# The product of expert activations and combine weights, in plain float32 on half-width stationary tiles

### What does this kernel compute?

```
logits   = einsum('bnd,des->bnes', x_n, mu_n)
dispatch = softmax(logits, axis=1)                       # over tokens
combine  = softmax(logits.reshape(B, N, E*S), axis=-1)   # over slots
slot_in  = einsum('bnd,bnes->besd', x_ln, dispatch)
h        = gelu(einsum('besd,edh->besh', slot_in, W1) + b1)
slot_out = einsum('besh,ehd->besd', h, W2) + b2
out      = einsum('bsd,bns->bnd', slot_out, combine)
x        = x + tanh(g_ffn) * out
```

### Which lines change?

`Q_step` multiplies the unsplit GELU output (`hid`, 64 stationary columns) and the unsplit transposed combine weights (`cT`) as float32, one product per expert. The first expert of a pair writes partitions 0 to 63, the second 64 to 127. The zero-padded `h_hi` and `h_lo`, their fill and their two splits go; the transposed weights are copied once instead of split, by ScalarE for even pairs and by VectorE for odd ones.

```diff
-        cT_hi = sb("cT_hi", [P, 4, 2, N], F32R)
-        cT_lo = sb("cT_lo", [P, 4, 2, N], F32R)
+        cT = sb("cT", [P, 4, 2, N])
-        h_hi = sb("h_hi", [P, NG, 4, H], F32R)
-        h_lo = sb("h_lo", [P, NG, 4, H], F32R)
...
-                    for tile in (h_hi, h_lo):
-                        pool.memset(as_f32(tile[:, :, :, :]), 0.0).then_inc(pl_hzero, 1)
...
-            def h_hi_step(b, q):
-                ac.wait_ge(ac_gelu, nth(b, 2, q))
-                ac.wait_ge(pe_Q, nth(b, NCH, -1))
-                if is_first(b):
-                    ac.wait_ge(pl_hzero, 2)
-                ac.activation(h_hi[:, 4 * q:4 * q + 4, 0:4:3, :],
-                              hid[:, q, :].rearrange("p (j t h) -> p j t h", t=2, h=H), ACT.Copy).then_inc(ac_h, 1)
...
-                ac.activation(cT_hi[:, g % 4, :, :].rearrange("p j n -> p (j n)"), used(T3_BANK[g % 4]),
+                ac.activation(cT[:, g % 4, :, :].rearrange("p j n -> p (j n)"), used(T3_BANK[g % 4]),
                               ACT.Copy).then_inc(ac_cT, 1)
...
-            def hidden_lo(b, q):
-                dv.wait_ge(ac_h, nth(b, 2, q))
-                split_lo(h_lo[:, 4 * q:4 * q + 4, 0:4:3, :], hid[:, q, :].rearrange("p (j t h) -> p j t h", t=2, h=H),
-                         h_hi[:, 4 * q:4 * q + 4, 0:4:3, :]).then_inc(dv_hlo, 1)
...
             def cT_step(b, g):
-                dv.wait_ge(ac_cT, nth(b, NG, g))
-                split_lo(cT_lo[:, g % 4, :, :].rearrange("p j n -> p (j n)"), used(T3_BANK[g % 4]),
-                         cT_hi[:, g % 4, :, :].rearrange("p j n -> p (j n)")).then_inc(dv_cT, 1)
+                dv.wait_ge(pe_T3, nth(b, NG, g))
+                dv.wait_ge(pe_Q, nth(b, NCH, g // 2 - 2) if g >= 4 else nth(b, NCH, -1))
+                dv.tensor_copy(cT[:, g % 4, :, :].rearrange("p j n -> p (j n)"),
+                               used(T3_BANK[g % 4])).then_inc(dv_cT, 1)
...
             def Q_step(b, c):
 
-                pe.wait_ge(ac_h, nth(b, 2, c // 2))
-                pe.wait_ge(dv_hlo, nth(b, 2, c // 2))
-                pe.wait_ge(dv_cT, nth(b, NG, 2 * c + 1))
+                pe.wait_ge(ac_gelu, nth(b, 2, c // 2))
+                cT_wait(b, 2 * c)
+                cT_wait(b, 2 * c + 1)
                 if c >= 2:
                     pe.wait_ge(dv_Q, nth(b, NCH, c - 2))
                 for i in range(2):
                     p = 2 * c + i
                     for t in range(2):
-                        lhs = [w[:, p, 2 * t:2 * t + 2, :].rearrange("p a h -> p (a h)") for w in (h_hi, h_lo)]
-                        last = mm_split(bank[c % 2][:, i * N:(i + 1) * N], lhs,
-                                        (cT_hi[:, p % 4, t, :], cT_lo[:, p % 4, t, :]), t == 0, t == 1)
+                        e = (2 * p + t) % 8
+                        last = mm(bank[c % 2][t * H:(t + 1) * H, i * N:(i + 1) * N],
+                                  hid[:, c // 2, e * H:(e + 1) * H], cT[:, p % 4, t, :], True, True)
                 last.then_inc(pe_Q, 1)
```

More of the change, by code:

```diff
@@ L167, in flamingo_kernel @@
         stored = sem("stored")
-        (pl_zero, pl_ident, pl_const, pl_scale, pl_w1, pl_w2, pl_mu_r, pl_diag, pl_mu, pl_rstd1, pl_hb, pl_hzero, pl_rstd2,
+        (pl_zero, pl_ident, pl_const, pl_scale, pl_w1, pl_w2, pl_mu_r, pl_diag, pl_mu, pl_rstd1, pl_hb, pl_rstd2,
          pl_rn) = map(sem, ("pl_zero", "pl_ident", "pl_const", "pl_scale", "pl_w1", "pl_w2", "pl_mu_r", "pl_diag", "pl_mu", "pl_rstd1",
-                            "pl_hb", "pl_hzero", "pl_rstd2", "pl_rn"))
+                            "pl_hb", "pl_rstd2", "pl_rn"))
         (pe_ctxT, pe_mu_ss, pe_mu_bc, pe_hT, pe_u, pe_y, pe_xT, pe_L, pe_T1, pe_T2, pe_G, pe_h, pe_T3, pe_Q, pe_sT,
@@ L174, in flamingo_kernel @@
         (ac_warm, ac_b2, ac_w1, ac_w2, ac_ctx, ac_tg, ac_sq, ac_mu, ac_var1, ac_hT, ac_silu, ac_act, ac_var2, ac_ssq, ac_xT, ac_exp1,
-         ac_disp, ac_G, ac_exp2, ac_gelu, ac_h, ac_cT, ac_Q, ac_sT) = map(
+         ac_disp, ac_G, ac_exp2, ac_gelu, ac_cT, ac_Q, ac_sT) = map(
             sem, ("ac_warm", "ac_b2", "ac_w1", "ac_w2", "ac_ctx", "ac_tg", "ac_sq", "ac_mu", "ac_var1", "ac_hT", "ac_silu", "ac_act", "ac_var2",
-                  "ac_ssq", "ac_xT", "ac_exp1", "ac_disp", "ac_G", "ac_exp2", "ac_gelu", "ac_h", "ac_cT", "ac_Q",
+                  "ac_ssq", "ac_xT", "ac_exp1", "ac_disp", "ac_G", "ac_exp2", "ac_gelu", "ac_cT", "ac_Q",
                   "ac_sT"))
@@ L180, in flamingo_kernel @@
          dv_nm2, dv_xc2, dv_xg, dv_xln, dv_ssg, dv_xT, dv_L, dv_M1, dv_M2, dv_disp, dv_rZ, dv_hs, dv_es, dv_Zn,
-         dv_hlo, dv_ep, dv_b2, dv_cT, dv_Q, dv_fin) = map(
+         dv_ep, dv_b2, dv_cT, dv_Q, dv_fin) = map(
             sem, ("dv_ids", "dv_cls", "dv_pick", "dv_ctx", "dv_mu_ss", "dv_mun", "dv_mu", "dv_mean1", "dv_xc1", "dv_hn",
                   "dv_hT", "dv_act", "dv_actlo", "dv_x1", "dv_nm2", "dv_xc2", "dv_xg", "dv_xln", "dv_ssg", "dv_xT",
-                  "dv_L", "dv_M1", "dv_M2", "dv_disp", "dv_rZ", "dv_hs", "dv_es", "dv_Zn", "dv_hlo", "dv_ep", "dv_b2", "dv_cT", "dv_Q",
+                  "dv_L", "dv_M1", "dv_M2", "dv_disp", "dv_rZ", "dv_hs", "dv_es", "dv_Zn", "dv_ep", "dv_b2", "dv_cT", "dv_Q",
                   "dv_fin"))
@@ L580, in iteration @@
                     act_hi_step(a, 3)
-                    cT_step(b, 1)
                     gelu_step(b, 0)
-                    h_hi_step(b, 0)
                     cT_step(b, 2)
-                    cT_step(b, 3)
                 else:
                     gelu_step(b, 0)
-                    h_hi_step(b, 0)
-                    for g in range(4):
-                        cT_step(b, g)
+                    cT_step(b, 0)
+                    cT_step(b, 2)
                 gelu_step(b, 1)
-                h_hi_step(b, 1)
                 Q_step(b, 0)
                 cT_step(b, 4)
-                cT_step(b, 5)
                 Q_step(b, 1)
@@ L599, in iteration @@
                 cT_step(b, 6)
-                cT_step(b, 7)
                 sT_step(b)
@@ L747, in hidden_scale @@
                 dv.wait_ge(dv_rZ, nth(b, 2, q))
-                dv.wait_ge(dv_hlo, nth(b, 2, -1))
+                dv.wait_ge(pe_Q, nth(b, NCH, -1))
                 dv.wait_ge(pe_h, nth(b, NCH, 2 * q + 1))
@@ L949, in iteration @@
                     act_lo_step(a, 3)
-                else:
-                    hidden_lo(b, 0)
-                cT_step(b, 0)
                 cT_step(b, 1)
@@ L955, in iteration @@
                     add_y(a, 2)
-                    hidden_lo(b, 0)
-                cT_step(b, 2)
                 cT_step(b, 3)
@@ L960, in iteration @@
                     add_y(a, 3)
-                hidden_lo(b, 1)
                 Q_step(b, 0)
@@ L964, in iteration @@
                     centre2(a)
-                cT_step(b, 4)
                 cT_step(b, 5)
@@ L968, in iteration @@
                 esum_split(b)
-                cT_step(b, 6)
                 cT_step(b, 7)
@@ L1093, in T1_step, with cT_wait @@
                 last.then_inc(pe_T1, 1)
+            def cT_wait(b, g):
+                pe.wait_ge((ac_cT, dv_cT)[g % 2], nth(b, NG // 2, g // 2))
             def T2_step(b, c):
@@ L1099, in T2_step @@
                     if c == 0:
-                        pe.wait_ge(dv_cT, nth(b, NG, -1))
+                        pe.wait_ge((ac_cT, dv_cT)[nt], nth(b, NG // 2, -1))
                     else:
@@ L1125, in T3_step @@
                 if g >= 4:
-                    pe.wait_ge(dv_cT, nth(b, NG, g - 4))
+                    cT_wait(b, g - 4)
                 elif g < 2:
@@ L1156, in sT_transposes @@
                 pe.wait_ge(dv_ep, nth(b, 2, 1))
-                pe.wait_ge(dv_cT, nth(b, NG, 4))
+                cT_wait(b, 4)
                 for nt in range(NT):
@@ L1323, in iteration @@
                 if a is not None:
-                    pe.wait_ge(dv_cT, nth(b, NG, 5))
+                    cT_wait(b, 5)
                     xT_transposes(a)
```

### What does the profiler show before the change?

One profiled execution on the slowest core, in us unless ns is written; L12 is line 12 of the kernel. 1 busy time (PEld: TensorE's weight loads), 2 busy tenths in 40 slices (PEclk: granted clock), 3 DMA queues, 4 the chain that ended last, 5 costly groups with the idle time before them and its releaser, 6 DMA issues.

```text
span 278.4 us, 5458 instructions
## 1 busy us (share of the span) xinstructions
PE 259.6 (93%) x1832; PEld 238.4 (86%) x1832; DVE 200.6 (72%) x421; ACT 170.7 (61%) x389; POOL 51.4 (18%) x66
## 2 busy tenths in 40 slices
PE   0899799578999999999999999999999999999995
PEld 0799658457899999889999998889999998889895
DVE  1666769998477996875596986964869956746872
ACT  2854477307983973458955960769929742499840
POOL 2102598980011011100110020100110110001200
PEclk9999869977999999999999999999999999999999
DMA  5995000200000000000000001000000000000001
GB/s 158 374 260 160 2 0 2 75 0 0 2 0 2 2 2 7 30 2 0 6 0 0 2 0 38 0 0 0 0 0 0 0 21 19 1 2 1 2 0 38
DMA packets 10708, 8.44 MB, mean 30 GB/s; under 512 B 5136, under 2 KB 9536, under 8 KB 10688
## 3 DMA queue, kind: packets, MB, share of 16 engines
q1 hardware_dynamic: 10256, 8.18, 10.0%
q10 hardware_dynamic: 432, 0.00, 0.1%
HBM read 7.13 MB, written 1.05 MB: 29 GB/s over the span
## 4 chain that ended last, share of the span: by engine, by line
PE 88%; DVE 5%; issue 3%; DMA 2%; ACT 1%; POOL 1%; DVEq 0%; ACTq 0%; POOLq 0%
PE bank L991 70%; PE bank L1091 5%; PE bank L1104 5%; PE bank L1136 5%; DMA x_all<-in_x 2%; DVE esum L765 1%; ACT junk L357 1%; PE bank L1041 1%; PE bank L1004 1%; PE bank L1185 1%; DVE xc L696 0%; DVE x_all L673 0%; DVE xc L692 0%; PE bank L1159 0%; DVE xc L628 0%
## 5 line engine op out<-in xcount | busy, mean ns | idle before, releaser
L408 ACT ACTIVATE dT<-bank,columns 128x256 f32<-128x256 f32 x64 | 29.5, 473 | 31.3 <-DVE columns L724 30.6
L717 DVE TENSOR_SCALAR_CACHE_REDUCE lg<-bank,columns 128x512 f32<-128x512 f32 x32 | 23.8, 749 | 13.4 <-PE bank L991 13.1
L991 PE MATMUL bank<-mu_hi,xT_hi 128*128 128x512 f32 x64 | 27.6, 432 | 4.0 <-issue 3.6
L277 POOL TENSOR_TENSOR hid<-hid,b_bc 128x512 f32<-128x512 f32 x8 | 10.7, 1339 | 110.5 <-DVE hid L750 110.5
L991 PEld LDWEIGHTS bank<-G,disp 128*128 128x128 f32 x256 | 29.9, 192 | 1.2 <-issue 0.7
L991 PE MATMUL bank<-G,disp 128*128 128x64 f32 x256 | 30.4, 274 | 0.1
L991 PE MATMUL bank<-mu_hi,xT_lo 128*128 128x512 f32 x64 | 26.3, 411 | 0.0
L991 PE MATMUL bank<-mu_lo,xT_hi 128*128 128x512 f32 x64 | 26.0, 407 | 0.0
L724 DVE TENSOR_REDUCE columns<-bank 128x2 f32<-128x512 f32 x32 | 20.6, 684 | 7.0 <-PE bank L1091 7.0
L432 ACT ACTIVATE lg<-lg,columns 128x512 f32<-128x512 f32 x32 | 21.4, 726 | 0.0
L618 DVE TENSOR_TENSOR cT_lo<-bank,cT_hi 128x512 fp32r<-128x512 f32 x32 | 20.4, 682 | 0.0
(11 more groups left out here) (135 smaller groups left out, 757.6 us busy)
## 6 DMA issues: line engine op xcount, KB each, us to landing
lg<-in_L_ffn_mu SPq DMA_DIRECT2D x4, 512.0 KB, 7.1
x_all<-in_x SPq DMA_DIRECT2D x4, 256.0 KB, 4.5
dT<-in_ctx SPq DMA_DIRECT2D x4, 256.0 KB, 5.3
G<-in_L_ffn_W SPq DMA_DIRECT2D x2, 512.0 KB, 10.9
disp<-in_L_ffn_W SPq DMA_DIRECT2D x1, 1024.0 KB, 7.0
out_x<-x_all SPq DMA_DIRECT2D x8, 128.0 KB, 1.7
b_bc<-in_L_ffn_b SPq DMA_DIRECT2D x1, 512.0 KB, 3.8
gam<-in_L_ffn_gamma SPq DMA_DIRECT2D x1, 128.0 KB, 8.1
```

Source lines behind the costliest of these rows:

```text
L277: pool.tensor_tensor(part, part, b1_bc[:, q * CW:(q + 1) * CW], ALU.add).then_inc(pl_hb, 1)
L408: last = ac.activation(dT[:, c % 2, s % EPC, :], bank[2 + g % 2][:, j * N:(j + 1) * N], ACT.Exp, bias=nmax_s[:, s:s + 1], accum_out=Z_s[:, ...
L717: dv.tensor_scalar(lg[:, nt, c * CW:(c + 1) * CW], used(j % 2), rnorm[:, 1, nt:nt + 1], None, ALU.mult, ALU.max, accum_out=mx[:, nt, c:c + ...
L991: return pe.matmul(out_ap, lhsT, rhs, start=start, stop=stop, skip_group_check=True)
```

### How long did it take before?

| | before |
|---|---|
| median of 3 runs (lowest to highest) | 275.89 us (275.39 to 277.18) |
| span of the profiled execution (its only time) | 278.4 us |
| PE matmul busy | 259.6 us, 93% |
| DVE busy | 200.6 us, 72% |
| ACT busy | 170.7 us, 61% |
| POOL busy | 51.4 us, 18% |
| mean granted TensorE clock, share of full speed | 0.975 |

### What did the forecast say?

The prediction took TensorE to bound the kernel: overlapping halves save 6.3 to 9.7 us, edges cost 1.7 us, sum -4.6 to -8.0 us. It forecast 269.5 us, range 266 to 282.

### Faster or slower?

The kernel now needs 3.4% less time.

| | before | after |
|---|---|---|
| median (lowest to highest, 4 runs each) | 276.18 us (275.39 to 277.18) | 267.49 us (267.38 to 267.75) |
| ratio, 95% interval | | 0.9661 (0.9608 to 0.9714) |
| span of the profiled execution | 278.4 us | 265.7 us |
| own time of the profiled execution | not recorded | 267.47 us |
| PE busy | 259.6 us | 250.9 us |

The kernel became 8.7 us faster. So the two profiles are compared stretch by stretch, not by their ends.

What follows compares the result with a forecast made beforehand.

Steps and rivals of the forecast that it cites:

- TensorE bounds the step, so its time is the kernel's: Q steps: TensorE, 88% of the last chain, runs matmuls without a gap; 16 steps cost 23.5 us.
- Four plain products cost more than twelve split ones if they run one after the other: Q step: eight float32 records in a row take 1.72 us, 27.5 us in all, 4.0 us more than before.
- the serial case: Q steps: halves run one after the other, 4.0 us more plus edges, 281.5 us; slower by over 1%: chance 0.32.
- The halves overlap: Q steps: two experts' records partly run side by side, 0.86 to 1.08 us a step, 6.3 to 9.7 us less.
- Edges of 1.7 us in all: Entering and leaving the Q steps costs perhaps 0.07 us on each of some 24 edges, 1.7 us.
- Nothing counted outside TensorE: ScalarE and VectorE lose half their copies and the hidden tile's split, but don't bound the step; counted as nothing.

Runs made afterwards that it cites:

- The first comparison: Kernel before against kernel after the change, 4 runs each: medians 276.18 and 267.49 us, ratio 0.9661.
- the second: Kernel before, unchanged, measured again beside the first three follow-up kernels: median 278.49 us, 2.3 us more than when first measured.
- the swapped order: Kernel after with the Q step's loops swapped, both products of one half before both of the other: 267.45 us (266.65 to 267.73).

### Why was the prediction right, and what it left out?

**The main cause.** The kernel became 8.7 us faster (276.18 to 267.49) because the products of two experts run at the same time in the two halves of TensorE's array. A step (`Q_step`) is four float32 products, each two records of the trace. With all four products of a step in the same half, and nothing else changed (half of the result is then left out), the kernel took 280.3 us in its one run instead of 267.5, and a step 1.87 us instead of 1.02. A second, smaller part comes from two fills on GpSimd that went with the zero-padded tiles: with them put back alone the kernel took 270.44 us, against 267.45 beside it without them.

**TensorE bounds the step, so its time is the kernel's: right.** TensorE is 90% of the chain that ended last, 88% before. A batch lost 1.78 us (58.88 to 57.10), four batches 7.1 us; the old kernel with its fills moved to the start took 274.77 us, 7.3 us more than the 267.45 us of the new products beside it.

**Four plain products cost more than twelve split ones if they run one after the other: right.** The prediction halved the 0.43 us of a 512-column float32 record to 0.215 us for 256 columns and reckoned 5.7 us more than before for the serial case, edges included, 281.5 us in all. With products of full width, which cannot overlap, records came 1.72/8 = 0.215 us apart. The kernel with all products in one half took 280.3 us, 5.5 us more than the old kernel with its fills out of the way (274.77). The plain format alone gained nothing: at full width the kernel took 277.77 us in its one run, 3 us more than those 274.77.

**The halves overlap: right, and more fully than reckoned.** The prediction let the second expert's first record run beside the first one's second, four to five record times a step. The trace shows pairs from the start: two records within 0.44 us where one is 0.43 long. A step is four record times, 4 x 0.216 = 0.86 us, and its edges. The Trainium skill ("TensorEngine Tiling (Array Packing)", Key Properties) says that tiles work independently; the trace agrees, 1.02 against 1.87 us.

**Edges of 1.7 us in all: too small.** By edges the prediction meant the time lost on entering and leaving the steps; it was read off the first matmul behind the transposes, 0.07 us each. A step takes 1.02 us where four record times are 0.86, and its first record starts 0.21 us after the last split product where 0.12 is usual: 0.25 us for a run of steps. Three runs a batch, twelve in all, make 3.0 us. At full width the first record starts after 0.12 us and eight take 8 x 0.215 us, so these edges belong to the half-width tiles. The Trainium skill ("TensorEngine Tiling (Array Packing)", Key Properties) says that a change of the tiling mode drains TensorE; that fits these edges, but no run here shows the drain itself. The two misses, overlap and edges, nearly cancel, which is luck: 16 steps at 0.86 us instead of 23.5 us save 9.7, less 3.0 is 6.7 us; the wait ahead of the first step of a batch, 0.1 us shorter, makes the rest of the 7.1.

**Nothing counted outside TensorE: this step failed.** The prediction looked at ScalarE's and VectorE's copies, which did not bound the step, and passed over the fills on GpSimd. In the first batch VectorE's two scalings from SBUF to SBUF, 128x256 float32, waited for GpSimd to finish its subtraction and both fills (x8 is the count; ns min/median/max, first and last start in us):

```profile
L650 DVE TENSOR_SCALAR xc<-xc,columns x8: 333/348/5944, 8.9 to 176.9; 128x256 f32<-128x256 f32 x8
```

The two take 6.20 us there, 2.71 without the fills, and at most other places, by the median, 0.35 us each. TensorE, behind them, stood idle for 3.05 us with the fills put back and for 0.6 us without them. The Trainium skill ("SBUF — State Buffer", Who interferes with whom) says that an instruction of VectorE in a mode that uses two ports and one of GpSimd shut each other out for their whole length, and names tensor_scalar, which these two are, among those that can enter such a mode; the trace agrees as far as the wait goes, the first scaling ending only when the second fill did, but does not show the mode.

**The sum.** 7.1 us of steps and 3.0 us of fills are 10.1 us. The first comparison showed 8.7, the second, with before at 278.49 us, 11.0. The kernel before took 275.39 to 279.53 us in ten runs of both and 282.31 in one, the new one 266.65 (in the swapped order) to 267.75. Why the old kernel varies so much more was not tried, so the fills' share of the 8.7 us is not settled: the steps' 7.1 us leave 1.6 of it, and put back by themselves the fills cost 3.0. The time lies in the range of 266 to 282 us, 2 us below the 269.5 forecast. The steps alone gave 7.1 us where 6.4 were forecast; what the gain has beyond that goes to the fills, which the prediction put at nothing.

### What carries over to other kernels?

Where a stationary tile is half zeros, use unpadded tiles that land in different halves of the output partitions: the overlap, 1.02 against 1.87 us a step, paid for the dearer float32 format, which at full width lost 3 us (one run). Count the entry and exit of every run of narrow tiles, about 0.25 us here, and put such runs together: two steps in a row took 1.88 us, two single ones 2.04. Look at what GpSimd does beside VectorE's SBUF-to-SBUF copies and scalings before calling it off the path: two fills of 1.8 us cost 3 us beside VectorE's scalings, and with them moved to the start, where GpSimd had nothing to do, the scalings took 2.71 us as they do without any fills.

### What did the runs show of the hardware?

- The order in the program does not matter to the overlap, at this depth. With both products of one half ahead of both of the other, four records still lay within 0.66 us, and the kernel took 267.45 us. Four records of the first half come first in the program, and two is what one half starts in that time (two within 0.65 us with all products in one half). So the last two of the first half were overtaken by records of the other half; this is inferred from the times, since a record does not say which half it is in.
- A float32 record of 256 moving columns costs 0.215 us at 64 and at 128 stationary columns, both at a granted clock of 1.00.
- GpSimd kept VectorE waiting over several instructions: the scaling that started at 55.77 us, beside the subtraction, was not let in between the subtraction and the first fill, nor between the two fills. It lasted 5.94 us and ended at 61.7 us, just behind the second fill (61.6 us).
